# Keys before the residual's norm at a turn's boundary, and a new order in the last turns of a transformer-and-experts kernel

**Trace summary.** One profiled execution on the slowest core, in us unless ns is written; L12 is line 12 of the kernel. 1 busy time (PEld: TensorE's weight loads), 2 busy tenths in 40 slices (PEclk: granted clock), 3 DMA queues, 4 the chain that ended last, 5 costly groups with the idle time before them and its releaser, 6 DMA issues.

```text
span 792.2 us, 10654 instructions
## 1 busy us (share of the span) xinstructions
PE 655.5 (83%) x3508; PEld 324.0 (41%) x3508; DVE 266.4 (34%) x666; ACT 156.9 (20%) x313; POOL 139.5 (18%) x129
## 2 busy tenths in 40 slices
PE   5888999999989685999979879879979888878940
PEld 1334544544545542455335335334434434434410
DVE  1886486888585473111101101101101101101100
ACT  1122442342341341111111111111111111111110
POOL 1112201210201203132211121112112112111020
PEclk9998999999988797999999999999989999999985
DMA  9971641200210544999999999999999999999945
GB/s 292 316 275 44 234 123 50 76 25 25 94 55 1 192 162 120 359 303 320 347 310 309 334 331 313 331 322 328 339 306 326 324 332 350 317 313 338 307 74 99
DMA packets 61935, 186.48 MB, mean 235 GB/s; under 512 B 7084, under 2 KB 7212, under 8 KB 61268
## 3 DMA queue, kind: packets, MB, share of 16 engines
q1 hardware_dynamic: 51939, 162.00, 59.0%
q0 software_dynamic: 9968, 24.14, 14.2%
HBM read 169.20 MB, written 18.87 MB: 237 GB/s over the span
## 4 chain that ended last, share of the span: by engine, by line
DMA 48%; PE 27%; DVE 11%; issue 7%; ACT 4%; POOL 0%; SPq 0%; ACTq 0%; DVEq 0%; POOLq 0%
DMA ring<-in_w_down 18%; DMA ring<-in_w_gate 15%; DMA ring<-in_w_up 13%; PE bank L1245 8%; PE bank L1259 5%; PE bank L1511 4%; PE bank L1379 3%; PE bank L1532 2%; DVE st_h L868 2%; PE bank L1328 1%; DMA out<-work,list_out 1%; PE bank L1344 1%; DVE hvar L973 1%; PE bank L1346 1%; DVE work L979 1%
## 5 line engine op out<-in xcount | busy, mean ns | idle before, releaser
L1511 PE MATMUL bank<-ring,work 128*64 128x352 f32 x992 | 161.9, 471 | 36.2 <-DMA ring<-in_w_up 27.4
L1511 PEld LDWEIGHTS bank<-ring,work 128*64 128x64 f32 x992 | 78.6, 140 | 125.8 <-issue 90.4
L1245 PE MATMUL bank<-wmem,work 128*120 128x512 f32 x256 | 115.4, 606 | 2.5 <-DVE wmem L959 1.8
L1532 PE MATMUL bank<-ring,work 128*64 128x512 f32 x372 | 92.7, 635 | 23.2 <-DMA ring<-in_w_down 13.1
L595 POOL DMA_INDIRECT out<-work,list_out x32 | 50.9, 1592 | 317.2 <-ACT work L810 205.4
L1201 DVE COPY work<-bank 128x256 f32<-128x256 f32 x32 | 13.6, 425 | 276.5 <-PE bank L1519 276.5
L1379 PE MATMUL bank<-wmem,work 128*120 128x352 f32 x256 | 78.7, 460 | 0.0
L552 POOL TENSOR_TENSOR work<-work,seen 120x480 f32<-120x480 f32 x32 | 38.0, 1219 | 191.0 <-ACT work L692 191.0
L1245 PEld LDWEIGHTS bank<-wmem,work 128*120 128x120 f32 x256 | 46.3, 186 | 61.3 <-issue 58.6
L1259 PE MATMUL bank<-wmem,work 128*120 128x512 f32 x112 | 57.6, 647 | 1.0 <-DVE wmem L883 1.0
L1532 PEld LDWEIGHTS bank<-ring,work 128*64 128x64 f32 x372 | 27.5, 142 | 74.0 <-issue 74.0
(11 more groups left out here) (145 smaller groups left out, 599.6 us busy)
## 6 DMA issues: line engine op xcount, KB each, us to landing
ring<-in_w_gate SPq DMA_DIRECT2D x62, 704.0 KB, 7.3
ring<-in_w_up SPq DMA_DIRECT2D x62, 704.0 KB, 5.9
ring<-in_w_down SPq DMA_DIRECT2D x62, 512.0 KB, 5.6
ring<-in_w_down SPq DMA_DIRECT2D x31, 384.0 KB, 7.3
work<-in_x SPq DMA_DIRECT2D x8, 480.0 KB, 5.7
work<-in_x_cols SPq DMA_DIRECT2D x7, 480.0 KB, 3.6
wmem<-in_w_tok SPq DMA_DIRECT2D x4, 512.0 KB, 6.5
out<-ring POOLq DMA_DIRECT2D x4, 512.0 KB, 10.2
```

Of the source, the lines that this page charges most:

```text
L1245: ins = pe.matmul(b[0:TILE, 0:cols], of[:, c, :], w[:, c, :], start=(c == 0), stop=(c == n - 1))
L1511: ins = pe.matmul(bank[b][CAP * h:CAP * h + CAP, 0:I], xgT[i][:, c, CAP * h:CAP * h + CAP], w[h][:, c, :], start=(c == 0), stop=(c == KH - 1))
L1532: ins = pe.matmul(bank[4][CAP * h:CAP * h + CAP, :], hT[i][0:w, c, CAP * h:CAP * h + CAP], of, start=(c == 0), stop=(c == len(IC) - 1))
```

**Starting point.**

| | us |
| --- | --- |
| median of 3 runs (787.54 to 791.07) | 789.46 |
| the profiled execution's own time | 793.77 |
| its span in the profile | 792.2 |

**Reference program.**

```python
h = layer_norm(layer_norm(x) @ W + b)            # 960 x 512
a = layernorm(h)
q, k, v = a @ Wq.T, a @ Wk.T, a @ Wv.T           # 16 heads of 32
q, k = layernorm(q * gamma + beta), layernorm(k * gamma + beta)
att = tril((q * 32**-0.5) @ k.T) ** 2            # within each clip
h = h + (att @ v / (att.sum(-1) + eps)) @ Wo.T
x2 = layernorm(h)
scores = softmax(x2 @ gate.T)                    # 64 experts, the top 6 of each token
y = sum over a token's 6 experts: score * (silu(x2 @ w_gate[e]) * (x2 @ w_up[e])) @ w_down[e]   # at most 64 tokens an expert
shared = (silu(x2 @ sw_gate) * (x2 @ sw_up)) @ sw_down
out = h + y + shared
```

**Patch.** In a turn, ACT now copies the keys of tile t first and then takes the root and the norm of tile t-1's residual; before, both stood at the end of turn t-1, ahead of `v_taken` and `a_turned`. VectorE's `scale_and_bias` moves behind `q_turned` in the same way. In the last two turns, VectorE and TensorE have a new order of routing steps, heads' sums and products; ACT takes the Exp ahead of the shared expert's second Silu. In the last round the shared expert's tile is finished before the last two down products, and its addition goes ahead of the last two scatters.

```diff
--- before.py
+++ after.py
@@ -586,8 +586,9 @@
 
             def expert_turn(q, pair, r, more):
                 first = isinstance(pair, int) and r == 0
-                shared = q == ROUND - 1 and not first
-                if shared:
+                last = isinstance(pair, int) and r == ROUNDS - 1
+                shared = not first and q >= (2 if last else ROUND - 1)
+                if shared and not (last and q == 3):
                     add_shared(r, pair)
                 tiles = 1 if first else r + shared
                 pool_done(y_ev, pair)
@@ -709,6 +710,9 @@
             def dense_turn(t, first=False, columns=True, rows=True, more=True):
 
                 k_turned(t)
+                if not first:
+                    root(3, r_mv, r_sd, t - 1, eps)
+                    x2_normed(t - 1)
                 scores_squared(t, range(KH))
                 if rows:
                     root(0, x_mv, x_sd, t + 3, eps_tok)
@@ -728,8 +732,6 @@
                     a_normed(t + 2)
                 if not more:
                     return
-                root(3, r_mv, r_sd, t, eps)
-                x2_normed(t)
                 v_taken(t + 1)
                 if columns:
                     a_turned(t + 2)
@@ -787,10 +789,10 @@
             s_turned(0, 0)
             x2_turned(TILES - 1)
             x2_kept(TILES - 1)
-            s_gated(0, 1)
             logits_taken(TILES - 1)
             act_.wait_ge(rt, (TILES - 1) * RT_STEPS + RT_CHOICE)
             nc.scalar.activation(logits[:, :, :], logits[:, :, :], ACT.Exp).then_inc(rt_exp, 1)
+            s_gated(0, 1)
             s_turned(0, 1)
             s_result(0)
 
@@ -836,8 +838,13 @@
             with act_.Fori(1, ROUNDS - 1) as r:
                 for q in range(ROUND):
                     expert_turn(q, ROUND * r + q, r)
-            for q in range(ROUND):
+            for q in range(2):
                 expert_turn(q, EPAIRS - ROUND + q, ROUNDS - 1)
+            gated(ROUND - 1, EPAIRS - 1)
+            s_turned(ROUNDS - 1, 1)
+            s_result(ROUNDS - 1)
+            for q in (2, 3):
+                result(q, EPAIRS - ROUND + q)
 
 
         @block.vector
@@ -1046,9 +1053,11 @@
                 nc.vector.tensor_tensor(s_a[0:TILE, h, :], s_a[0:TILE, h, :], bank[6][0:TILE, 0:SH], ALU.mult)\
                     .then_inc(sh_ok, 1)
 
-            def dense_turn(t, rows=True, route=True, lists=True):
+            def dense_turn(t, first=False, rows=True, route=True, lists=True):
 
                 q_turned(t)
+                if not first:
+                    scale_and_bias(3, t - 1, r_sd, r_rs, r_nb)
                 if lists:
                     route_slots(t - 3)
                 if rows:
@@ -1071,39 +1080,40 @@
                 qk_variance(t + 1)
                 qk_scaled(t + 1)
                 residual(t)
-                scale_and_bias(3, t, r_sd, r_rs, r_nb)
 
             def last_turns():
                 t = TILES - 2
                 q_turned(t)
+                scale_and_bias(3, t - 1, r_sd, r_rs, r_nb)
                 route_slots(t - 3)
                 route_mask(t - 2)
                 route_list(t - 3)
+                route_place(t - 2)
+                route_slots(t - 2)
                 divided(t)
-                route_place(t - 2)
                 with_beta(t + 1, 0)
-                route_slots(t - 2)
                 with_beta(t + 1, 1)
-                columns_of(0)
                 qk_variance(t + 1)
                 qk_scaled(t + 1)
+                columns_of(0)
                 residual(t)
-                scale_and_bias(3, t, r_sd, r_rs, r_nb)
-                route_list(t - 2)
 
                 t = TILES - 1
                 q_turned(t)
+                scale_and_bias(3, t - 1, r_sd, r_rs, r_nb)
+                route_list(t - 3)
                 route_mask(t - 2)
+                route_place(t - 2)
+                route_slots(t - 2)
                 divided(t)
-                route_place(t - 2)
                 s_gated(0, 0)
-                route_slots(t - 2)
+                route_list(t - 2)
                 route_mask(t - 1)
-                route_list(t - 2)
                 residual(t)
                 scale_and_bias(3, t, r_sd, r_rs, r_nb)
                 route_place(t - 1)
                 route_slots(t - 1)
+                route_list(t - 1)
 
             patch_stats(0)
             v.wait_ge(consts, 2)
@@ -1139,7 +1149,7 @@
             qk_scaled(0)
             v.wait_ge(consts, 7)
             nc.vector.tensor_scalar(empty_row[CAP:P, :], empty_row[CAP:P, :], float(-CAP), None, ALU.add)
-            dense_turn(0, route=False, lists=False)
+            dense_turn(0, first=True, route=False, lists=False)
             dense_turn(1, route=False, lists=False)
             dense_turn(2, lists=False)
             with v.Fori(3, TILES - 3) as t:
@@ -1149,14 +1159,13 @@
 
 
             by_tile = [TILE, TILES, E]
-            s_gated(0, 1)
             route_mask(TILES - 1)
-            route_list(TILES - 2)
-            route_place(TILES - 1)
             v.wait_ge(rt_exp, 1)
             nc.vector.tensor_reduce(rowsum[:, :], logits[:, :, :], AX.X, ALU.add).then_inc(sc, 1)
             v.wait_ge(sc, 1)
             nc.vector.reciprocal(rowsum[:, :], rowsum[:, :]).then_inc(sc, 1)
+            route_place(TILES - 1)
+            s_gated(0, 1)
             v.wait_ge(sc, 2)
             nc.vector.tensor_tensor(logits[:, :, :], logits[:, :, :], rowsum[:, :].unsqueeze(2).to_broadcast(by_tile),
                                     ALU.mult).then_inc(sc, 1)
@@ -1432,37 +1441,38 @@
                 slot_lists(t - 3)
                 x2_columns(t - 1)
                 gate_logits(t - 1)
+                qkv(t + 1, (0,))
+                queue_places(t - 2)
                 heads_sums(t)
-                qkv(t + 1, (0, 1))
-                queue_places(t - 2)
+                qkv(t + 1, (1, 2))
                 attention_out(t)
                 slot_lists(t - 2)
-                qkv(t + 1, (2,))
 
                 t = TILES - 1
                 qk_columns(t)
                 scores(t)
                 x2_columns(t - 1)
                 gate_logits(t - 1)
-                heads_sums(t)
                 done(pe, s_sq, TILES * KH - 1)
                 pe.wait_ge(sw_in, 96)
-                s_gate_up(0, 0)
+                s_gate_up(0, 0, (0,))
                 queue_places(t - 2)
+                heads_sums(t)
+                s_gate_up(0, 0, (1,))
+                slot_lists(t - 2)
                 attention_out(t)
-                slot_lists(t - 2)
+                s_gate_up(0, 1, (0,))
+                queue_places(t - 1)
                 s_inner(0, 0)
-                queue_places(t - 1)
-                s_gate_up(0, 1, (0,))
                 x2_columns(t)
-                s_gate_up(0, 1, (1,))
                 gate_logits(t)
                 slot_lists(t - 1)
+                s_gate_up(0, 1, (1,))
+                queue_places(t)
                 s_inner(0, 1)
                 s_down(0, 0)
-                queue_places(t)
+                slot_lists(t)
                 s_down(0, 1)
-                slot_lists(t)
 
             pe.wait_ge(small_in, 16)
             for c in range(KI):
@@ -1570,8 +1580,20 @@
             with pe.Fori(1, ROUNDS - 1) as r:
                 for q in range(ROUND):
                     expert_turn(q, ROUND * r + q, r)
-            for q in range(ROUND):
-                expert_turn(q, EPAIRS - ROUND + q, ROUNDS - 1)
+            def last_round():
+                p, t = EPAIRS - ROUND, ROUNDS - 1
+                for q in range(2):
+                    expert_turn(q, p + q, t)
+                gate_up(3, p + 3, *slot_no_of(p + 3))
+                inner(2, p + 2)
+                s_inner(t, 1)
+                s_down(t, 0)
+                s_down(t, 1)
+                inner(3, p + 3)
+                for q in (2, 3):
+                    down(q, p + q, *slot_no_of(p + q))
+
+            last_round()
 
 
 _INS = ['x', 'x_cols', 'w_tok', 'b_tok', 'gb1', 'g2', 'b2', 'wq_t', 'wk_t', 'wv_t', 'wo_t', 'gamma', 'beta', 'gate_t',
```

**Predicted.** TensorE was taken as busy nearly throughout each dense turn, waiting at the boundary for ACT's key copy. Terms 4.5 + 1.5 + 5 + 0.5 + 2 = 13.5 us, 12 kept, gave 777.5 us, range 768 to 786.

**Outcome.** The kernel now needs 1.2% less time.

| | us |
| --- | --- |
| before, median of 10 runs (783.55 to 796.06) | 787.3 |
| changed, median of 10 runs (772.82 to 781.62) | 778.93 |
| ratio, with its 95% interval | 0.988 (0.9846 to 0.9914) |

The kernel is faster by 1.2%; 0.988 of 787.3 us is 9.4 us less (6.8 to 12.1 by the interval), and the medians differ by 8.4 us. The ratio is that of the means of the fast runs, which leave out the run of before at 796.06 us. The profiled execution of the changed kernel took 772.82 us, the shortest of its ten, and that of before 793.77 us, longer than nine of the ten runs above.

What follows compares the result with a forecast made beforehand.

Steps and rivals of the forecast that it cites:

- Middle turns: Boundary of five middle turns: key copy ahead of the norm saves 0.7 to 1.1 us each, 4.5 us in all.
- The clock: Two turns of 173.0 to 233.5 us, at 0.94 and 0.92: without such waits the granted clock may stay up, 1 to 2 us.
- The last two turns: Scores there wait 3.21 and 3.81 us for the key copy; earlier copies and the new order of products save 5 us together.
- The routing tail: Its order changes but the chain of mask, place, slots and list stays; 0.5 us saved.
- the end: Last round: the shared addition starts before the last two down products, three additions stay serial on one counter; 2 us saved.
- The case named for the other side: Every turn: squares and GpSimd's masking start over a microsecond later, TensorE waits, clock drops more often; about 796 us; slower: 0.04.
- The expert part only shifts: Expert part between routing and the end: fed by weight transfers that begin when routing ends, it should only shift.

**Why the prediction was partly right: the gain, and the terms that were not there.**

A turn is cut here from the start of its scores to that of the next turn's; there are eight, counted from 1. The kernel before and the changed one were each traced twice. The scores need VectorE's copy of the queries and ACT's copy of the keys.

**The main cause.** The time comes from the turn's boundary: with ACT's key copy ahead of the residual's norm, and VectorE's scale for the norm behind the query copy, TensorE no longer waits for the keys. With that alone the kernel took 779.41 us, the changed one 778.93 and the one before 787.3; with all other parts of the change and the old boundary it took 786.42. From the first scores to the last it is 190.1 us in the changed kernel, 198.95 in the second trace of before. TensorE's waits up to the start of the last scores, those before the first and the last scores included, show it. In the second trace of the kernel before (engine, line, releaser: us in total, times, longest):

```profile
PE bank L1328 <- ACT work L687: 14.2, 7, 3.8
PE bank L1344 <- POOL work L552: 2.5, 2, 2.1
PE bank L1245 <- ACT X2T L701: 1.9, 1, 1.9
...
PE bank L1328 <- DVE work L923: 0.7, 1, 0.7
```

and in both traces of the changed kernel:

```profile
PE bank L1306 <- DVE work L1035: 3.6, 4, 1.5
PE bank L1337 <- DVE work L930: 3.4, 3, 2.0
PE bank L1353 <- POOL work L552: 2.5, 2, 2.1
PE bank L1353 <- DVE token L1043: 1.3, 2, 0.7
```

14.2 us for the key copy are gone. 3.6 us for the slot comparisons, 2.7 more for the query copy (3.4 in place of 0.7) and 1.3 for the list sum have come in.

**Middle turns: the step was right.** The prediction gave each of five middle turns 0.7 to 1.1 us, 4.5 in all, and named the later slot comparisons as the loss. From the scores of turn 1 to those of turn 6, over five boundaries, it is 136.64 us instead of 141.35 in the second traces, so 4.7 us less, at a clock of 1.00 in all but the first of these turns of both kernels. Turn by turn the gain is 1.1, 1.2, 1.7, 0.4 and 0.3 us: in turns 4 and 5 TensorE's new waits, 0.77 and 0.76 us for the slot comparisons and 0.65 and 0.67 for the list sum, take most of it back. It needs both halves: with ACT's order alone the first six turns took 166.26 us, where it was 169.75 before and 163.18 in the changed kernel.

**The clock: a term that was not the change's.** The prediction added 1 to 2 us for two turns in which the granted clock had been 0.94 and 0.92. In a second trace of the unchanged kernel, with the same waits, it is 1.00, and these turns take 29.00 and 28.40 us instead of 30.42 and 30.11. The drops cost 1.4 and 1.7 us in one execution; how many of the others had them is not shown. An average clock below 1.00 in a single trace was taken for a property of the order.

**The last two turns: the step that failed.** The prediction took 5 us from them, because the scores of turns 7 and 8 waited 3.21 and 3.81 us for the keys, and counted the new order there as no loss. Those waits did fall, to 0.69 and 2.02 us, and up to the last scores the step holds: by the second traces the turn that ends with the first of these waits is 1.9 us shorter (26.54 in place of 28.40), the one that ends with the second 2.3 (26.93 in place of 29.20). But the last turn, from its scores to the copy of the experts' row lists, is 42.03 us in place of 39.26, so 2.8 us longer. Of the 5 us, 1.4 remain. The new order gains in turn 7 and loses in the last turn.

With the boundary alone and the old order, turn 7 took 30.25 us, no less than before. VectorE's routing there now runs beside GpSimd's masking, and three of its instructions grow. The same instructions of turn 7, VectorE's timeline, before (first trace):

```profile
233.86 0.25 DVE L995 TENSOR_SCALAR logits<-logits_now,best 120x64 f32<-120x64 f32 x1
234.03 0.25 DVE L997 TENSOR_SCALAR choice<-logits_now,best 120x64 f32<-120x64 f32 x1
...
236.04 0.56 DVE L1007 TENSOR_TENSOR work<-expert_no,bestf 120x384 f16<-120x384 f32 x1 [0.74 <-PE bank L1297]
```

and with the boundary alone, with GpSimd's and TensorE's rows:

```profile
229.76 4.67 POOL L552 TENSOR_TENSOR work<-work,seen 120x480 f32<-120x480 f32 x4 [22.46 <-ACT work L692]
...
230.40 0.61 DVE L996 TENSOR_SCALAR logits<-logits_now,best 120x64 f32<-120x64 f32 x1
...
230.94 1.23 DVE L998 TENSOR_SCALAR choice<-logits_now,best 120x64 f32<-120x64 f32 x1
...
233.34 1.50 DVE L1008 TENSOR_TENSOR work<-expert_no,bestf 120x384 f16<-120x384 f32 x1
...
235.59 0.18 DVE L1037 TENSOR_TENSOR token<-token,bank 128x32 f32<-128x32 f32 x1
...
235.87 0.65 PE L1347 MATMUL bank<-work 120*32 120x120 f32 x8 [2.29 <-issue]
```

The three together are 3.34 us in place of 1.06, the list sum behind them ends at 235.77, and the heads' sums, which share its PSUM bank and wait for it in the program, start 2.29 us late. In the changed kernel the three still take 3.37 us, but the new order puts the query product ahead of the heads' sums, and turn 7 falls to 26.9 us. The page "SBUF — State Buffer" of the Trainium skill, section "Who interferes with whom", says that a VectorE instruction with two inputs in SBUF, or in a two-port mode that a `tensor_scalar` can enter, and a GpSimd instruction that reads SBUF contend for a shared pair of ports, and that the one that issues first has it for its whole length; this trace agrees, as 1.23 us is about one of GpSimd's four instructions (4.67 / 4 = 1.17 us).

In the last turn the new order of VectorE places and compares slots before it divides, and TensorE's heads' sums come behind half of the shared product. TensorE's timeline of the changed kernel:

```profile
262.84 0.46 PE L1355 MATMUL bank<-work,ones 120*32 120x120 f32 x8
...
269.19 5.39 PE L1254 MATMUL bank<-wmem,work 128*120 128x512 f32 x8 [3.03 <-DVE work L941]
274.41 2.53 PE L1388 MATMUL bank<-wmem,work 128*120 128x352 f32 x8
...
280.46 1.67 PE L1254 MATMUL bank<-gt,work 128*120 128x64 f32 x8 [1.20 <-ACT X2T L702]
...
282.50 5.05 PE L1388 MATMUL bank<-wmem,work 128*120 128x352 f32 x8
287.34 0.26 PE L1292 MATMUL bank<-mask,upper 120*120 120x64 f16 x1
```

and with the old order behind the same boundary:

```profile
271.06 3.67 PE L1254 MATMUL bank<-wmem,work 128*120 128x512 f32 x8
...
284.66 0.95 PE L1254 MATMUL bank<-gt,work 128*120 128x64 f32 x8
...
289.20 0.24 PE L1292 MATMUL bank<-mask,upper 120*120 120x64 f16 x1 [0.17 <-DVE mask L1018]
```

TensorE stands 3.03 us before the attention's output product, and behind it the product takes 5.39 us, where it takes 3.67 with the old order. Counted from the turn's scores (251.31 and 256.82) the last gate logits start after 29.15 us against 27.84. Half of a shared product then stands between them and the last places: 5.05 us, where eight such matmuls at 274.41 take 2.53 at the other level of the clock, and the places start after 36.03 us against 32.38. The last turn as a whole, changed and then with the old order (stretch, length, busy time of the engines, then the granted clock, DMA share and GB/s):

```profile
251.31:293.37 42.06, 32.76 (x217) 19.91 (x218) 26.27 (x80) 14.68 (x24) 4.85 (x4) 0.80 0.39 121
256.82:295.34 38.52, 29.22 (x220) 17.97 (x220) 26.26 (x79) 15.18 (x25) 4.75 (x4) 0.91 0.50 165
```

TensorE is idle for 9.30 us in both (42.06 - 32.76 and 38.52 - 29.22). So the waits only moved, and the 3.5 us are its busy time at the lower clock. The loss repeats: 42.06 and 42.03 us at 0.80 in the two traces of the changed kernel, 38.52 and 38.55 at 0.91 in the two with the old order behind the new boundary. But the order does not bring it alone. With the new order and the old boundary, in one trace, the last turn took 39.36 us at 0.87; the same wait of 3.03 us is there, and the product behind it takes 3.69 us:

```profile
280.25 3.69 PE L1251 MATMUL bank<-wmem,work 128*120 128x512 f32 x8 [3.03 <-DVE work L940]
```

Why the clock falls there only with the new boundary is not shown.

**The routing tail and the end.** The 0.5 us for the tail was not there; it lies in the same last turn. At the end the prediction took 2 us for the shared addition's place and said that three additions remain in a row. From the third-last down product to the first of the three it is 15.17 and 14.98 us, in place of 17.17 and 16.66 us, so 2.0 and 1.7 us less. To the last transfer's issue 1.9 and 0.9 us remain, and behind the new boundary with the old orders 1.0 (33.23 us with the new last round, 34.23 without). In the kernel's time this cannot be told from nothing: 778.77 and 779.41 us.

**Why the total was near all the same.** The prediction's sum was 13.5 us, of which it kept 12. By the second traces it is 4.7 + 1.4 + 0.9 = 7.0 us; with the clock drops of the first trace of before the first six turns alone give 10 us. The medians say 8.4. Too much were the last two turns (3.6 us), the clock (1.5), the routing tail (0.5) and the end (1.1); the middle turns gave 0.2 more, and 1.5 had been held back. That the time came within 1.4 us of the 777.5 foretold was in part luck: the 12 us were taken from 789.46 us, a median of three runs, where ten runs gave 787.3, and this made up 2.2 of the 3.6 us that the gain fell short. The case named for the other side, that the squares and GpSimd's masking start later and TensorE waits there, with the clock dropping more often, did not come: the wait for the masking is 2.5 us in the second trace of before and in both of the changed kernel, and from the second turn to the sixth the clock stayed at 1.00. The new waits were for VectorE, 3.6 and 1.3 us, and ate only a part of the gain.

**The expert part only shifts.** Its transfers carry the same data in both kernels, and its length did not follow the change: 437.52 and 430.64 us in two executions of the kernel before, 427.31 and 434.39 in two of the changed one. In the first pair of traces it makes 10.2 of the 21.0 us between the spans, in the second it goes 3.8 us the other way.

**What to carry to other kernels.**

Where a matmul stage waits at a loop's boundary, look for the copy that releases it and for what its engine does just before that is needed later; move both, and on every engine that feeds the stage, since with one of two copies moved about half of the gain came. When an order brings an engine's work forward, look for the engine that it will then run beside, and check the next stage's waits before counting its wait as saved. Look at TensorE's busy time beside its idle time: a new order that leaves the idle time as it was can still cost 3.5 us in one turn by the level of the clock. A single trace on either side can differ by more than the change is worth: cut both at the same instructions, and take a second trace before a clock level or a transfer-bound part goes into the sum.

**What the runs showed of the hardware.**

Beside GpSimd's float32 multiplications of 120 x 480, VectorE's `tensor_scalar` of 120 x 64 took 1.23 us in place of 0.25, and a `tensor_tensor` of 120 x 384 1.50 us in place of 0.56. Behind the same wait of 3.03 us the same eight matmuls took 5.39 us in two traces of one kernel and 3.69 in a trace of another that differs only at the turns' boundary. The same program had a granted clock of 0.94 and 0.92 in two turns of one execution and 1.00 in another, worth 3.1 us; and a part of some 430 us that streams weights at about 325 GB/s differed by 7 us between two executions of the same kernel. What made it differ, the chip that ran it included, is not shown.
